# Two attentions of a four-layer kernel under another table of slots

## The chip, the cores and the metric

The kernel runs on one core of a Trainium2 chip, in one launch. The metric is the device time of one execution in microseconds (us). Before the change the median of three runs is 3009.08 us (3008.83 to 3013.89).

## The reference

The model takes x of shape 2 x 1024 x 256 and a context of 2 x 154 rows of 256, and runs four layers, each an attention and then a feed-forward with experts. Every part is added to x with a gate, tanh of a scalar:

```
x = x + tanh(g_xattn[1]) * _L1_xattn_ref(ctx_1024, _layernorm(x), mask, ...)
...
x = x + tanh(g_xattn[3]) * _L3_xattn_ref(_layernorm(x), ctx_1024, ...)
```

The change touches the attentions of layer 1 and layer 3 alone. Both have queries from the 1024 rows of a batch, and 1178 keys (1024 rows of the batch and 154 of the context), heads of 64, a softmax over the keys, a product with the values, and an output product that is summed over the heads. Layer 1 has 4 heads, normalises queries and keys of each head, and masks context keys. Layer 3 has 16 heads:

```
q = split_heads(xn @ Wq);  k, v = xn @ Wkv;  mem = split_heads(memories @ Wm)
k = concatenate([k, mem]);  v = concatenate([v, mem])
attn = softmax(q @ k.T * 64 ** -0.5)
out = merge_heads(attn @ v) @ Wo + bo
```

## The kernel before, in words

Both attentions share one class, `Attention`, and one set of functions (lines 1841 to 2372). Work goes by units. A unit is one pair of heads of one batch: layer 1 has 4 units, layer 3 has 16 (8 pairs, two batches; even units are batch 0, with u = 0, odd ones batch 1, with u = 1). A unit has 40 slots, n = 0 to 39: two blocks of 512 queries, by 10 chunks of up to 128 keys, by two heads. Two slots, one for each head, make a "pair".

In each slot TensorE multiplies one chunk of keys with the 512 queries in two matmuls (L2068 and L2069, the second a correction for the rounding of the first and the subtraction of the row's maximum) into one of two banks, and ScalarE takes the exponent of it (L2118). VectorE adds the exponents up over the chunks ("sums", L2250), and after every few pairs (a "group") TensorE multiplies the kept exponents with the values (L2056, 12 to 20 matmul records in a row). Kept exponents have `pairs_kept` places, so an exponent waits for the sum that frees its place (L2109).

Around this main line other work is laid into slots by the tables `L1_PLAN` and `L3_PLAN` (lines 1824 to 1838):

- `own` and `ahead`: 16 "maxima" a unit. TensorE makes the scores of 128 queries with all keys (L2013, in layer 1 with a mask matmul L2015), and VectorE reduces them to a maximum (L2203, function `largest`). There is one set of three banks for this, so scores m wait until maximum m-1 is read (L2006). The first 13 of the next unit's maxima are made ahead, the last three in their own unit.
- `side`: side products, through two banks of their own. `nA` and `nB` turn the maxima; `t0` and `t1` sum the exponents over partitions (L1952), for block 0 of this unit and block 1 of the one before; `o0` to `o3` are the output products of the unit before (L1959); `e0`, `e1` are those of the last unit. In layer 3, `q0`, `q1`, `k0`, `k1`, `kc`, `v0` to `v4` are the projections for the next unit (L2756, L2748).
- `sums`: the slot in which VectorE adds up each pair (41 is slot 1 of the next unit).
- `keep_after`: the slot of a block at which ScalarE takes the finished output block off its bank (L2134). `invert_after`: so many slots after `t0` or `t1` VectorE inverts the totals (L2208). `last_t0`: the slot of `t0` in the last unit.

Each engine runs its own program, in order, and they meet through semaphores only. In each pair TensorE first multiplies the keys of both slots, then does the side products and scores of both slots, then a group's products with the values (`attention_pe`, L2038). In each slot VectorE first handles the side products, then the inverse of the totals, then the maximum, then the sums (`attention_dve`, L2212). The inverse first waits until the totals have been moved by DMA (L2207).

SyncE issues all DMAs of the attentions from one queue. Its order within a unit is written out in `attention_sync` (L2288) and isn't part of the tables: copies of the next unit's queries and keys (`double_parts`, L2328), then the moves of totals for `t1` (`move_totals`, L2258), then, in layer 3, `extra("v4")`, then the moves for `t0`, then `extra("o3")`:

```
        double_parts(sp, a, unit + 1, 1 - u)
    move_totals(sp, a, uses, "t1", number(unit, -1), 1)
    if extra is not None:
        extra("v4")
    move_totals(sp, a, uses, "t0", number(unit, 0), 0)
```

In even units of layer 3 `extra("v4")` waits until TensorE has finished the side product `v4` and then loads the next pair of heads' weights, in four DMAs of 128 KB (L2790, L2791); the last even unit has nothing more to load. In odd units it does nothing. `move_totals` issues two DMAs of 2 KB, waits for the inverse on VectorE, writes it to HBM, and reads it back spread over partitions; GpSimd then scales the block with it (L2280), which `o0` to `o3` wait for.

Of the kernel before, what the change touches and what calls it, by code (L numbers as in the profile page):

```python
# [1808 lines left out]
class Plan:  # L1809
# [13 lines left out]

L1_PLAN = Plan(
    groups=(3, 3, 4), pairs_kept=5,
    side=dict(t1=7, nB=10, o0=12, o1=16, o2=24, t0=29, o3=32, nA=33, e0=37, e1=38),
    own=(2, 4, 7),
    ahead=(9, 10, 12, 14, 18, 23, 27, 28, 31, 32, 32, 35, 38),
    sums=(6, 7, 10, 13, 16, 16, 22, 22, 22, 23, 27, 28, 34, 36, 37, 37, 39, 41),
    keep_after=5, invert_after=6, last_t0=25)  # L1830

L3_PLAN = Plan(
    groups=(5, 5), pairs_kept=8,
    side=dict(q0=1, q1=3, k0=4, k1=5, kc=6, v0=8, t1=9, o0=10, nB=11, v1=14, v2=17, o1=18, v3=25, v4=27, t0=29, nA=31, o2=34, o3=37, e0=38, e1=39),
    own=(2, 4, 7),
    ahead=(9, 10, 12, 14, 17, 20, 22, 26, 28, 31, 33, 35, 38),
    sums=(9, 11, 12, 14, 17, 17, 20, 20, 25, 26, 29, 30, 31, 33, 37, 39, 39, 39),
    keep_after=4, invert_after=4, last_t0=29)


class Attention:
# [1506 lines left out]
```

## Time and profile before

| | us |
|---|---|
| median of three runs | 3009.08 |
| the profiled execution | 3013.07 |
| its span, first to last instruction | 3011.3 |
| TensorE busy / VectorE busy / ScalarE busy in the span | 2703.1 / 1862.9 / 1127.3 |
| start of layer 1's first unit, of its last unit | 422.8, 626.0 |
| start of layer 3's first unit, of its last unit | 1581.8, 2566.1 |

A unit starts where its first L2068 starts. Each of the units between the first and the last takes 65 us, in both layers. A busy share of TensorE is no measure of its peak, since matmuls overlap and their ends are modelled; what counts in these stages is the idle time ahead of an instruction and what ended it.

### The profile page before, as it was taken

How to read it: one execution, taken by the hardware profiler on the slowest of the kernel's cores; microseconds unless marked ns; L12 is line 12 of the kernel's file. 1: busy time of each engine (PE TensorE's matmuls, PEld its weight loads, DVE VectorE, ACT ScalarE, POOL GpSimd, SP SyncE). 2: the span in 40 equal slices, each digit the busy share in tenths (PEclk: the TensorE clock that was granted, in tenths of full speed). 3: DMA queues.
4: the chain of work that ended last, by engine and by line, in shares of the span. 5: the costliest groups of instructions: out<-in, count | busy, mean ns of one | idle time of the engine just before them, and what ended most of it. 6: DMA issues, size and time to landing. Idle time of an engine off the chain costs nothing. (4 is left out here: it accounts for less than half of the span.)

```text
span 3011.3 us, 44072 instructions
## 1 busy us (share of the span) xinstructions
PE 2703.1 (90%) x13516; PEld 1937.5 (64%) x13517; DVE 1862.9 (62%) x3076; ACT 1127.3 (37%) x2323; POOL 534.6 (18%) x614
## 2 busy tenths in 40 slices
PE   5797769995998798999969999999999999888997
PEld 4697445544887587999945555665555655456665
DVE  4412568876554535434467888888888888773443
ACT  1232544541321114444434554554554554421111
POOL 0133110000444010000020000000000000017776
PEclk9698769995999788999979999999999999989999
DMA  1343011102232101000011111111111111026655
GB/s 43 109 146 113 16 31 23 26 12 95 84 106 77 60 1 57 28 14 14 1 26 32 27 43 22 35 27 27 35 32 36 26 32 23 13 72 168 157 148 114
DMA packets 151851, 161.99 MB, mean 54 GB/s; under 512 B 40594, under 2 KB 121334, under 8 KB 151478
## 3 DMA queue, kind: packets, MB, share of 16 engines
q1 hardware_dynamic: 114038, 102.40, 12.3%
q0 software_dynamic: 21280, 34.11, 4.8%
q10 hardware_dynamic: 16416, 24.12, 2.3%
q8 instruction: 49, 0.80, 0.1%
q14 instruction: 68, 0.56, 0.1%
HBM read 114.16 MB, written 27.51 MB: 47 GB/s over the span
## 5 line engine op out<-in xcount | busy, mean ns | idle before, releaser
L2118 ACT ACTIVATE l3a_pt<-l3a_banks 128x512 f32<-128x512 f32 (+2 forms) x640 | 360.5, 596 | 379.4 <-PE l3a_banks L2069 372.7
L2203 DVE TENSOR_REDUCE l3a_maxima<-l3a_banks 128x1 f32<-128x1178 f32 x256 | 352.2, 1377 | 116.4 <-PE l3a_banks L2013 115.0
L2250 DVE TENSOR_TENSOR l3a_sums<-l3a_sums,l3a_pt 128x1024 f32<-128x1024 f32 (+2 forms) x288 | 358.3, 1244 | 11.5 <-ACT l3a_pt L2118 2.9
L2068 PE MATMUL l3a_banks<-l3a_q,l3a_k 128*128 128x512 f32 (+2 forms) x640 | 289.4, 452 | 3.6 <-ACT l3a_pt L2118 2.0
L2056 PE MATMUL l3a_banks<-l3a_pt,l3a_v 128*64 128x512 f32 (+2 forms) x1280 | 288.9, 597 | 0.0
L2069 PE MATMUL l3a_banks<-l3a_q,l3a_k 72*128 72x512 f32 (+5 forms) x640 | 253.4, 396 | 0.0
L2280 POOL TENSOR_TENSOR l3a_out_t<-l3a_out,l3a_shared 128x512 f32<-128x512 f32 x32 | 47.1, 1472 | 1016.5 <-DMA l3a_shared<-l3a_inverse 1016.5
L2013 PE MATMUL l3a_banks<-l3a_k,l3a_q 128*128 128x512 f32 (+1 forms) x768 | 203.1, 373 | 14.2 <-DVE l3a_maxima L2203 14.2
L2056 PEld LDWEIGHTS l3a_banks<-l3a_pt,l3a_v 128*64 128x64 f32 (+2 forms) x1280 | 86.1, 136 | 167.6 <-issue 151.1
L2068 PEld LDWEIGHTS l3a_banks<-l3a_q,l3a_k 128*128 128x128 f32 (+2 forms) x640 | 115.7, 181 | 120.0 <-issue 59.7
L2013 PEld LDWEIGHTS l3a_banks<-l3a_k,l3a_q 128*128 128x128 f32 x768 | 140.0, 192 | 70.8 <-DVE l3a_maxima L2203 33.1
L3020 POOL DMA_INDIRECT out_dram<-l3f_y_rows,l3f_token_index x96 | 147.7, 1538 | 43.5 <-issue 31.1
L1705 DVE TENSOR_TENSOR l2f_hidden_lo<-l2f_hidden,l2f_hidden_hi 128x512 fp32r<-128x512 f32 x128 | 88.4, 692 | 100.8 <-ACT l2f_hidden L1634 100.8
L1013 PE MATMUL l1f_p_h<-l1f_xt_tile,l1f_w 128*128 128x128 f32 x1184 | 142.2, 279 | 7.1 <-issue 6.2
L1013 PEld LDWEIGHTS l1f_p_h<-l1f_xt_tile,l1f_w 128*128 128x128 f32 x1184 | 137.9, 195 | 14.6 <-issue 14.2
L3116 PE MATMUL l3f_p_h<-l3f_xt,l3f_w 128*128 128x320 f32 x512 | 144.7, 436 | 1.2 <-DVE l3f_xt L3278 1.2
L1633 ACT ACTIVATE l2f_hidden_hi<-l2f_p_h,l2f_b_pair 128x512 fp32r<-128x512 f32 x128 | 89.3, 698 | 150.3 <-PE l2f_p_h L1582 140.8
L1596 PE MATMUL l2f_p_y<-l2f_w_hi,l2f_hidden_lo 128*128 128x256 f32 x512 | 144.7, 283 | 0.0
L1596 PE MATMUL l2f_p_y<-l2f_w_hi,l2f_hidden_hi 128*128 128x256 f32 x512 | 144.6, 282 | 0.0
L1596 PE MATMUL l2f_p_y<-l2f_w_lo,l2f_hidden_hi 128*128 128x256 f32 x512 | 143.5, 280 | 0.0
L2069 PEld LDWEIGHTS l3a_banks<-l3a_q,l3a_k 72*128 72x128 f32 (+5 forms) x640 | 116.7, 182 | 20.1 <-issue 6.7
L2756 PE MATMUL l3a_side<-chip_xt,l3a_w 128*128 128x512 f32 x256 | 126.0, 617 | 2.9 <-ACT chip_xt L146 2.0
(583 smaller groups left out, 5387.1 us busy)
## 6 DMA issues: line engine op xcount, KB each, us to landing
l3f_w<-in_L_ffn_w SPq DMA_DIRECT2D x96, 256.0 KB, 3.8
l0f_w<-in_L_ffn_W ACTq DMA_DIRECT2D x12, 1024.0 KB, 6.6
l1f_w<-in_L_ffn_W ACTq DMA_DIRECT2D x18, 512.0 KB, 4.5
l2f_w<-in_L_ffn_w SPq DMA_DIRECT2D x16, 512.0 KB, 4.5
l3a_q<-l3a_q SPq DMA_DIRECT2D x64, 128.0 KB
l3a_k<-l3a_k SPq DMA_DIRECT2D x64, 128.0 KB, 2.3
l3a_shared<-l3a_inverse SPq DMA_DIRECT2D x64, 128.0 KB, 3.0
l0f_w<-in_L_ffn_W SPq DMA_DIRECT2D x4, 1024.0 KB, 7.4
```

Source lines behind the costliest of these rows:

```text
L1013: ins = pe.matmul(p_h[:, bank, (f % 2) * P:(f % 2 + 1) * P], w[:, u, c, f * P:(f + 1) * P], xt_tile[:, c * P:(c + 1) * P], start=c == 0, s ...
L1596: ins = pe.matmul(p_y[:, bank, half * D:(half + 1) * D], h[:, n % 2, f, j * P:(j + 1) * P], a[:, u, 1, f * D:(f + 1) * D], start=f == 0 an ...
L2013: ins = pe.matmul(banks[:, c, 0:end - at], lhs, a.k1[:, u, h, at:end], start=True, stop=not masked)
L2056: pe.matmul(a.o_bank[h * HEAD:(h + 1) * HEAD, :], project.values(unit, u, c, h), a.pt[0:rows, a.pt_slot(u, 2 * pair + h), :], start=c == 0 ...
L2068: pe.matmul(a.st_bank[0:rows, n % 2, :], a.k1[:, u, h, row:row + rows], a.q1[:, u, h, queries], start=True, stop=False)
L2069: pe.matmul(a.st_bank[0:rows, n % 2, :], a.k2[second, u, h, row:row + rows], a.q2[second, u, h, queries], start=False, stop=True).then_inc ...
L2118: act.activation(a.pt[0:rows, a.pt_slot(u, n), :], a.st_bank[0:rows, n % 2, :], ACT.Exp, bias=bias, scale=scale).then_inc(a.exped, 1)
L2203: dve.tensor_reduce(a.maxima[:, m:m + 1], banks.rearrange("p a b -> p (a b)")[:, 0:KEYS], AX.X, ALU.max).then_inc(a.maxed, 1)
L2250: dve.tensor_tensor(total, total, a.pt[0:rows, slot:slot + 2, :].rearrange("p h q -> p (h q)"), ALU.add).then_inc(a.summed, 1)
L2756: ins = pe.matmul(out, w[:, k, c, :], source[:, c, at:at + out.shape[1]], start=c == 0, stop=c == DC - 1)
L3020: pool.indirect_dma_start(sums, bass.IndirectOffsetOnAxis(token_index[0:n, u, j:j + 1], 0), y_rows[0:n, u, j, :], None, bounds_check=TOKEN ...
L3116: ins = pe.matmul(p_h[:, k + f, 0:CAP], w[:, u, c, f * P:(f + 1) * P], xt[:, c, u * CAP:(u + 1) * CAP], start=c == 0, stop=c == DC - 1)
```

## The change

Only the two tables change. `groups` and `pairs_kept` stay as they are, and so does every function.

```
 L1_PLAN = Plan(
     groups=(3, 3, 4), pairs_kept=5,
-    side=dict(t1=7, nB=10, o0=12, o1=16, o2=24, t0=29, o3=32, nA=33, e0=37, e1=38),
-    own=(2, 4, 7),
-    ahead=(9, 10, 12, 14, 18, 23, 27, 28, 31, 32, 32, 35, 38),
-    sums=(6, 7, 10, 13, 16, 16, 22, 22, 22, 23, 27, 28, 34, 36, 37, 37, 39, 41),
-    keep_after=5, invert_after=6, last_t0=25)
+    side=dict(o0=2, t1=7, nB=10, o1=11, o2=20, o3=29, t0=31, nA=35, e0=35, e1=37),
+    own=(0, 2, 6),
+    ahead=(8, 12, 14, 16, 18, 19, 20, 23, 27, 28, 30, 33, 36),
+    sums=(6, 6, 12, 15, 17, 18, 19, 19, 22, 25, 25, 27, 31, 33, 34, 36, 41, 41),
+    keep_after=2, invert_after=4, last_t0=23)
 
 L3_PLAN = Plan(
     groups=(5, 5), pairs_kept=8,
-    side=dict(q0=1, q1=3, k0=4, k1=5, kc=6, v0=8, t1=9, o0=10, nB=11, v1=14, v2=17, o1=18, v3=25, v4=27, t0=29, nA=31, o2=34, o3=37, e0=38, e1=39),
-    own=(2, 4, 7),
-    ahead=(9, 10, 12, 14, 17, 20, 22, 26, 28, 31, 33, 35, 38),
-    sums=(9, 11, 12, 14, 17, 17, 20, 20, 25, 26, 29, 30, 31, 33, 37, 39, 39, 39),
-    keep_after=4, invert_after=4, last_t0=29)
+    side=dict(q0=0, q1=1, o0=2, k0=3, k1=5, kc=7, t1=9, nB=10, o1=14, v0=17, v1=21, o2=23, v2=25, v3=26, t0=27, o3=29, nA=31, v4=35, e0=36, e1=39),
+    own=(1, 2, 7),
+    ahead=(11, 13, 14, 18, 21, 22, 25, 26, 28, 30, 33, 35, 38),
+    sums=(4, 7, 9, 12, 14, 19, 20, 20, 21, 27, 28, 31, 34, 35, 38, 38, 38, 41),
+    keep_after=2, invert_after=6, last_t0=25)
```

A row of a window (rows 1 and 7) has the stretch, its length, the busy us and instructions of TensorE, its weight loads, VectorE, ScalarE and GpSimd, TensorE's granted clock, the DMA share and GB/s. A row of a timeline has start, us, engine, line, what is done, and in brackets the idle time ahead of it with what ended it. A row of waits has the total us, the times and the longest.

## Rows read from the trace of the kernel before

**Rows 1.** Windows: one unit of layer 1, one of layer 3, layer 3's loop.
```profile
495.87:560.93 65.06, 59.74 (x253) 33.19 (x252) 55.16 (x55) 32.42 (x59) 2.71 (x2) 0.95 0.11 27
...
1980.61:2045.68 65.07, 64.72 (x296) 38.73 (x295) 54.47 (x55) 33.24 (x65) 3.04 (x3) 1.00 0.14 34
...
1655.47:2566.05 910.58, 905.62 (x4119) 541.94 (x4117) 762.97 (x757) 463.47 (x897) 41.21 (x29) 1.00 0.13 31
```

**Rows 2.** TensorE's waits in layer 3's loop: total us, times, longest.
```profile
PE l3a_banks L2013 <- DVE l3a_maxima L2203: 5.0, 14, 0.4
```

**Rows 3.** TensorE's waits in layer 1's units 1 and 2, 495.87 to 625.95.
```profile
PE l1a_banks L2013 <- DVE l1a_maxima L2203: 6.7, 6, 1.5
PE l1a_banks L2068 <- ACT l1a_pt L2118: 3.9, 6, 0.9
```

**Rows 4.** Timeline of even unit 6 of layer 3 from v4: start, us, engine, line.
```profile
2028.81 1.04 PE L2748 MATMUL l3a_side<-l3a_w,chip_ctxt 128*78 128x128 f32 x8
...
2030.04 0.39 SPq L2730 DMA_DIRECT2D l3a_w<-in_L_xattn_Wq  x1
...
2031.59 0.42 SPq L2730 DMA_DIRECT2D l3a_w<-in_L_xattn_Wm  x1
...
2032.98 1.16 SPq L2261 DMA_DIRECT2D l3a_totals<-l3a_sums  x2
...
2039.06 0.18 DVE L2208 RECIPROCAL l3a_totals<-l3a_totals 128x8 f32<-128x8 f32 x1
2039.27 0.37 SPq L2263 DMA_DIRECT2D l3a_inverse<-l3a_totals  x1
...
2044.54 1.29 POOL L2280 TENSOR_TENSOR l3a_out_t<-l3a_out,l3a_shared 128x512 f32<-128x512 f32 x1 [23.27 <-DMA l3a_shared<-l3a_inverse]
2044.80 0.35 SPq L2733 DMA_DIRECT2D l3a_wo<-in_L_xattn_Wo  x1
```

**Rows 5.** SyncE's waits, 1650 to 2500: total us, times, longest.
```profile
SPq L2730 <- PE l3a_side L2748: 62.5, 6, 10.8
```

**Rows 6.** DMA issues (median to landing), tiles l3a_totals and l3a_maxima (min/median/max), 1650 on.
```profile
l3a_totals<-l3a_sums SPq DMA_DIRECT2D x52, 2.0 KB, 2.1
...
DMA to landing us min/median/max: 1.5/2.0/2.9
...
L2203 DVE TENSOR_REDUCE l3a_maxima<-l3a_banks x226: 1331/1384/1386, 1650.0 to 2563.7; 128x1 f32<-128x1178 f32 x113
```

**Rows 7.** Windows at layer 3's end and ahead of layer 2's feed-forward; columns as rows 1.
```profile
2625.00:2628.00 3.00, 1.08 (x4) 0.23 (x4) 1.67 (x1) 0.00 (x0) 0.00 (x0) 0.86 0.00 0
2628.00:2631.00 3.00, 0.48 (x1) 0.50 (x2) 2.38 (x2) 0.00 (x0) 0.00 (x0) 0.50 0.00 0
2631.00:2634.00 3.00, 3.00 (x8) 2.02 (x6) 1.37 (x3) 0.00 (x0) 0.00 (x0) 0.51 0.00 0
...
1130.00:1134.00 4.00, 0.00 (x0) 0.00 (x0) 2.40 (x9) 0.00 (x0) 0.00 (x0) 0.76 0.01 2
1134.00:1138.00 4.00, 0.06 (x1) 0.07 (x1) 2.58 (x15) 0.00 (x0) 0.00 (x0) 0.50 0.32 45
...
1142.00:1146.00 4.00, 4.00 (x22) 4.00 (x21) 3.36 (x11) 3.49 (x11) 0.00 (x0) 0.53 0.35 110
```

**Rows 8.** Timeline of layer 1's unit 1, slots 32 and 33, and its clock.
```profile
552.30 0.81 PE L2013 MATMUL l1a_banks<-l1a_k,l1a_q 128*128 128x512 f32 x3 [1.49 <-DVE l1a_maxima L2203]
...
550.00:555.00 5.00, 3.51 (x18) 1.89 (x18) 3.75 (x4) 0.04 (x1) 0.00 (x0) 1.00 0.00 0
```

**Rows 9.** Timeline of layer 1's unit 1: casts, output products, sums, copy, values.
```profile
505.67 1.26 ACT L2643 CAST l1a_k<-l1a_k_t 64x512 fp32r<-64x512 f32 x2
506.96 0.59 ACT L2134 COPY l1a_out<-l1a_banks 128x512 f32<-128x512 f32 x1
...
521.22 1.02 PE L1959 MATMUL l1a_side<-l1a_wo,chip_xn 128*128 128x256 f32 x4
522.07 1.20 DVE L2250 TENSOR_TENSOR l1a_sums<-l1a_sums,l1a_pt 128x1024 f32<-128x1024 f32 x1
```

**Rows 10.** TensorE's waits at layer 3's end, 2616 to 2640.
```profile
PE l3a_side L1952 <- DVE l3a_sums L2250: 2.3, 1, 2.3
```

## The prediction

> **What bounds the kernel now.** I read the windows of single units first. In layer 3's loop a unit takes 65.0 us with TensorE busy for 64.7 of them at a granted clock of 1.00, its upper level, 2.4 GHz; VectorE is busy for 54.5 and ScalarE for 33.2 [rows 1]. Over the 14 loop units TensorE's idle time adds up to 910.58 - 905.62 = 5.0 us. The view of waits agrees: 5.0 us, 14 times 0.4 us, all before scores that wait for a maximum [rows 2]. So TensorE bounds layer 3; the table can win 5 us there at the most, and whatever holds TensorE up is paid in full. Layer 1 has no projections. Its units take 65.06 us with TensorE busy for 59.7 [rows 1], and the waits of units 1 and 2 are 6.7 us for maxima and 3.9 us for exponents, 5.3 us a unit [rows 3]. Next I read the timeline of an even unit of layer 3, since SyncE's order isn't in the table: `v4` ends, SyncE loads weights, then moves `t0`'s totals, then VectorE inverts them [rows 4]. SyncE's own waits show that it already stands waiting for `v4`, 62.5 us in 6 units [rows 5]. Before the change this costs nothing, as `v4` (slot 27) comes before `t0` (29).
>
> **The change, layer 3, even units.** In the new table `t0` is at 27 and `v4` at 35. SyncE still waits for `v4` ahead of `t0`'s totals. VectorE is to invert these at 27 + 6 = 33, where the wait for the totals stands ahead of maximum 10 (ahead, slot 33). Behind it in VectorE's queue are that maximum, the sum of slot 34, maximum 11 and the rest. TensorE, in the pair of slots 34 and 35, makes `v4` and then at once scores 11, which need maximum 10. So from `v4` to scores 11 TensorE waits for this chain:
>
> - `v4` ends at 2028.81 + 1.04 = 2029.85, the first weight load is issued at 2030.04: 0.19 us [rows 4].
> - Four weight loads, from 2030.04 to 2031.59 + 0.42 = 2032.01: 1.97 us [rows 4].
> - Two moves of totals take 1.16 us to issue [rows 4], so the second starts after about 0.6, and lands 2.1 us after its issue (1.5 to 2.9 with the next DMA counted in) [rows 6]: 2.7 us.
> - The inverse 0.18 [rows 4], the maximum 1.38 [rows 6], and 0.2 for the hop back to TensorE (as the one from TensorE to SyncE above): 1.76 us.
>
> The sum is 6.6 us. Bounds: 6.0 with the shortest landing, 7.4 with the longest. Nothing covers it, since TensorE has no other work in its order between `v4` and scores 11, and nothing gives it back, since it has 0.4 us of idle time in a unit. Seven units load weights (even units 0 to 12; unit 14 has no next pair): 7 x 6.6 = 46 us.
>
> What comes later in that chain has room. From the inverse to the end of GpSimd's scaling it is 2044.54 + 1.29 - 2039.06 = 6.8 us, and the output weights are issued 0.26 us after the scaling starts [rows 4], so `o0` could run some 12 us after `v4`. In the new table it stands in the next unit's slot 2, behind 6.6 us of waiting, three pairs' work and 4.5 us of products with values: about 20 us after `v4`.
>
> **The clock after such a stop.** At layer 3's end TensorE stands still for 4.3 us, from 2626.2 to 2630.5 (busy for the last 0.48 of the second window); the granted clock is 0.50 (1.2 GHz) from 2628 to 2634, so for 3.5 us after the restart [rows 7]. After the 8 us without work that end at 1138 it is still 0.53 in the window from 1142 to 1146 [rows 7], nearly 8 us on. After a stop of 1.49 us it stayed at 1.00 [rows 8]. A stop of 6.6 us lies between the first two: the half clock would cover 3.5 to 8 us of work, and costs half of that, 1.7 to 3.9 us. I take 2.0, near the stop of 4.3 us: 7 x 2.0 = 14 us, bounds 0 (if the clock holds, as after 1.49 us) and 27.
>
> The Trainium skill (TensorE: Matmul & The Clock Gate, HAM oscillation) says that a kernel whose waits for DMA leave TensorE idle restarts at the half clock each time. By that rule each of the seven stops pays; without it the sum is 14 us less, the second rival below. The rows at layer 3's end agree with it.
>
> **The rest of layer 3.** Loop units: laying the new table's work beside the old durations, VectorE carries about 5.6 us of the old unit into the new one (maximum 12 and three sums), then keeps `q0`, `q1` and reduces own maximum 13 while TensorE spends 4.3 us on the products with values. I find own scores 15 no longer late, and at most 0.4 us of waiting for `nB` at slot 10. All 5.0 us saved is one bound, 6 us lost the other; I take -3. First unit: eight own maxima stand in slots 0 to 7 there, and the new table puts `o0` and a sum (1.2 [rows 9]) ahead of the last of them: +1 (0 to +3). Last unit: one sum instead of three stands behind the last output product, and the 2.3 us wait for that sum [rows 10] gets shorter: -2 (-2.3 to 0).
>
> **Layer 1.** SyncE has no `v4` there, and the order `t1` (7), `t0` (31) fits its queue. In slots 2 to 6 ScalarE is the bound, with two casts a slot of 1.26 us together [rows 9]. `o0` (1.02 us [rows 9], 0.86 from start to start) goes from slot 12 into that stretch, where TensorE waits anyway: -0.86. The copy of the block, 0.59 [rows 9], leaves the stretch for slot 2, where ScalarE waits for the products with values; own scores 13 come in ahead of it in slot 0, +0.64: together about 0. Scores 9 and 10 in one slot, 32, cost 1.49 us [rows 8]; that goes. But scores 4 and 5 now stand in slots 18 and 19 of one pair, with two sums of 1.2 us [rows 9] laid between on VectorE: +1.4 to +3. In all -1 a unit (-4 to +3), for three units -3 (-12 to +9). The last unit has no scores ahead, and I put it at 0.
>
> **Sum.** 46 + 14 - 3 + 1 - 2 - 3 = 53 us. The profiled execution took 3013.07 (span 3011.3 and 1.8 around it), 4.0 above the median; with the change 3066 in its terms, and against the median of 3009.08 it is 3062.
>
> **The rivals.**
> - *Forecast*, the stop and the half clock: 3062. Chance 0.60.
> - *The stop without the half clock.* For it: short stops at full clock, as above. Against: each row of a stop of over 4 us. 3062 - 14 = 3048. Chance 0.23.
> - *SyncE's delay runs on into the odd unit*, so that `o0` in slot 2 waits for GpSimd or for the output weights too. Against it stand the 8 us of room above. If that room is gone, about 5 us more in 7 units: 3097. Chance 0.05.
> - *The other side, faster.* The place is VectorE's wait in slot 33. If VectorE comes there later than the totals land, 4.9 us after `v4` ends, the wait is free. For it: its 54.5 us of work are packed late in the unit, as three sums in slot 38 show. Against: it is idle for 10 us of each unit, and in slot 30 of the new table it has no backlog. It decides from 4.9 us of backlog on. Layer 1 would then show its best, up to 5.3 us in three units (16), and layer 3 its 5: 3009 - 21 = 2988. Chance 0.06.
> - *No change.* Half of VectorE's wait covered, the clock held, and layer 1 some 12 better and layer 3 5 better: 23 - 17 = 6 us, within a measurement's reach. Chance 0.04.
> - That leaves 0.02 for what I haven't seen.
>
> **The numbers.** The likeliest case by itself: low 7 x 6.0 + 7 x 1.7 - 5 - 2 - 12 = 35, or 3044; high 7 x 7.4 + 7 x 3.9 + 6 + 3 + 9 = 97, or 3106, with all bounds at once. The second rival spreads by 10 about 3048, so the range starts at 3036; above 3088 all the upper bounds would have to meet, or the third rival be true. Range 3036 to 3088. Faster by over 0.2% (6 us, what a measurement of this kernel can tell from no change): 0.06; within: 0.04; slower: 0.90.
>
> **What would show it.** In the profile after, TensorE waits for maxima (L2013 after L2203) seven times for about 6.6 us, once in each even unit but the last; VectorE's L2208 shows an idle time of 7 us or more before it, released by a DMA; SyncE's L2261 follows right behind L2730; even units of the loop take about 73 us, odd ones 65, and the windows behind the stops show a clock under 1.00. Layer 1's units stay within 4 us of 65. The forecast is wrong if even units keep to 65 us, or if odd units grow by several us as well.

## The result, and the profile after

The changed kernel takes 3074.31 us (median of four runs, 3068.58 to 3078.52) against 3008.95 for the kernel before beside it: a ratio of 1.0218, interval 1.0201 to 1.0235. It is slower, by 65 us. The profiled execution of after is the quickest of its four: 3068.58 us, 55.5 more than the profiled execution of before (3013.07), and 55.5 is what the two traces can explain.

Windows of after, unit by unit: layer 3's first unit, units 1, 2, 3 and 14, then the last unit and what follows it up to 2690 (stretch, its length, busy us of TensorE, weight loads, VectorE, ScalarE and GpSimd, granted clock, DMA share, GB/s).

```profile
1573.53:1660.59 87.06, 73.86 (x290) 44.51 (x290) 55.50 (x54) 33.67 (x64) 2.18 (x2) 0.86 0.11 26
1660.59:1725.51 64.92, 64.61 (x296) 38.54 (x295) 54.54 (x54) 32.89 (x65) 2.53 (x3) 1.00 0.13 29
1725.51:1799.40 73.89, 67.41 (x296) 40.07 (x295) 54.62 (x54) 33.48 (x65) 3.59 (x3) 0.93 0.13 32
1799.40:1864.44 65.04, 64.73 (x297) 38.73 (x295) 54.55 (x54) 32.43 (x64) 2.77 (x2) 1.00 0.12 26
2555.68:2620.77 65.09, 64.79 (x296) 38.58 (x295) 54.54 (x54) 32.90 (x65) 3.11 (x3) 1.00 0.12 27
2620.77:2690.00 69.23, 59.01 (x236) 28.51 (x234) 48.11 (x55) 26.94 (x50) 3.50 (x3) 0.93 0.04 10
```

Read the lengths first. Odd units keep to 65 us, as in [rows 1]. Unit 14, the even unit that loads no weights, keeps to 65.09 too. Unit 2 takes 73.89; the other even units up to 12 take 73.0 to 73.8. Then compare busy time with length in unit 2: 73.89 - 67.41 = 6.5 us idle, and TensorE's busy time is 2.7 us longer than in [rows 1] for the same 296 matmul records, at a clock of 0.93.

The timeline of unit 2 from `v4` on (start, us, engine, line, what is done, idle time ahead of it and what ended that) answers to [rows 4]:

```profile
1786.15 1.03 PE L2748 MATMUL l3a_side<-l3a_w,chip_ctxt 128*78 128x128 f32 x8
...
1787.38 0.40 SPq L2730 DMA_DIRECT2D l3a_w<-in_L_xattn_Wq  x1
...
1788.94 0.42 SPq L2730 DMA_DIRECT2D l3a_w<-in_L_xattn_Wm  x1
1789.47 1.16 SPq L2261 DMA_DIRECT2D l3a_totals<-l3a_sums  x2
1792.13 0.20 DVE L2208 RECIPROCAL l3a_totals<-l3a_totals 128x8 f32<-128x8 f32 x1 [8.34 <-DMA l3a_totals<-l3a_sums]
1792.25 1.36 DVE L2203 TENSOR_REDUCE l3a_maxima<-l3a_banks 128x1 f32<-128x1178 f32 x1
...
1793.66 1.35 PE L2013 MATMUL l3a_banks<-l3a_k,l3a_q 128*128 128x512 f32 x3 [6.48 <-DVE l3a_maxima L2203]
...
1797.84 0.35 SPq L2733 DMA_DIRECT2D l3a_wo<-in_L_xattn_Wo  x1
```

The chain can be read down the page. `v4` ends at 1787.18. SyncE issues the four weight loads up to 1789.36, and the totals behind them at 1789.47. They land, and VectorE, idle for 8.34 us, inverts them at 1792.13. Maximum 10 follows, and at 1793.66 TensorE goes on, after 6.48 us. In [rows 4] the same SyncE instructions stand in the same order and hold up nobody. The output weights are issued at 1797.84, 10.7 us after `v4` ended, well ahead of `o0` in the odd unit.

The waits of TensorE from 1640 to 2640, and of SyncE from 1650 to 2600 (total us, times, longest), and what the totals' users waited for:

```profile
PE l3a_banks L2013 <- DVE l3a_maxima L2203: 45.4, 8, 6.5
PE l3a_banks L2068 <- ACT l3a_pt L2118: 2.7, 9, 0.3
...
SPq L2730 <- PE l3a_side L2748: 133.5, 6, 22.5
...
  DMA l3a_totals<-l3a_sums: 58.0, 7
```

The 5.0 us of [rows 2], in 14 small waits, have become 45.4 us. One of the 8 waits is the last unit's, 0.5 us; seven are stops. The SyncE row, 62.5 us in [rows 5], points to the cause: SyncE stands 22 us and more for `v4`, and the totals of `t0`, made in slot 27, cannot move until `v4` in slot 35 is done. VectorE waits 58.0 us in seven times for them.

Windows of 5 us across that stop, columns as above:

```profile
1785.00:1790.00 5.00, 2.19 (x15) 1.61 (x13) 0.00 (x0) 2.03 (x6) 0.00 (x0) 0.94 0.25 73
1790.00:1795.00 5.00, 1.34 (x4) 1.15 (x5) 2.61 (x3) 0.00 (x0) 0.00 (x0) 0.50 0.17 36
1795.00:1800.00 5.00, 5.00 (x14) 2.89 (x13) 2.88 (x3) 2.37 (x4) 1.28 (x1) 0.54 0.31 79
1800.00:1805.00 5.00, 5.00 (x16) 2.47 (x16) 4.75 (x5) 3.01 (x6) 0.00 (x0) 1.00 0.01 5
```

The clock falls to 0.50 (1.2 GHz) within the stop and is back at 1.00 by 1800, some 6 us after the restart at 1793.66. The stop's second price is work at half speed.

Layer 1, units 1 and 2 and their waits, answer to [rows 1, 3]:

```profile
495.45:560.03 64.58, 58.33 (x251) 32.85 (x251) 55.28 (x56) 32.49 (x59) 4.23 (x2) 0.97 0.11 26
560.03:625.40 65.37, 58.44 (x251) 33.78 (x251) 56.12 (x56) 32.39 (x59) 3.33 (x2) 0.97 0.12 26
...
PE l1a_banks L2068 <- ACT l1a_pt L2118: 7.3, 12, 1.2
PE l1a_banks L2013 <- DVE l1a_maxima L2203: 6.3, 6, 1.6
```

Nothing is won in these two units: they take 65 us as before, the waits for maxima fell by 0.4 us, and those for exponents rose by 3.4.

The whole difference: layer 3 from its first unit to the end of the span went from 1429.5 to 1493.4 us, +63.9. Of that the 14 loop units are 2620.77 - 1660.59 = 960.18 against 910.58, +49.6; the first unit 87.06 - 73.69 = +13.4; the last unit and the rest +0.9. All ahead of layer 3 together is 8.3 us shorter (it starts at 1573.53 against 1581.8): layer 1's attention, from its first scores to its last output product, 3.2 of it, and the rest in stretches that the change doesn't touch, 1.7 ahead of these scores and 3.4 between that attention and layer 3's first unit. So profiles differ by several us for no reason of the change.

### The profile page after: what moved, and what is told of

It is laid out like the page before. It is cut to its first block and busy times, and to the rows that moved or that the text cites. A ratio compares the mean times of both kernels' runs of the same rounds, so it can differ in the third digit from the quotient of the medians.

```text
span 3066.9 us, 44072 instructions
## 1 busy us (share of the span) xinstructions
PE 2710.4 (88%) x13516; PEld 1939.0 (63%) x13517; DVE 1864.2 (61%) x3076; ACT 1124.6 (37%) x2323; POOL 538.6 (18%) x614
## 5 line engine op out<-in xcount | busy, mean ns | idle before, releaser
L2118 ACT ACTIVATE l3a_pt<-l3a_banks 128x512 f32<-128x512 f32 (+2 forms) x640 | 354.2, 595 | 340.4 <-PE l3a_banks L2069 322.4
L2250 DVE TENSOR_TENSOR l3a_sums<-l3a_sums,l3a_pt 128x1024 f32<-128x1024 f32 (+2 forms) x288 | 351.1, 1219 | 9.6
L2068 PE MATMUL l3a_banks<-l3a_q,l3a_k 128*128 128x512 f32 (+2 forms) x640 | 296.3, 463 | 6.2 <-ACT l3a_pt L2118 4.5
L2013 PE MATMUL l3a_banks<-l3a_k,l3a_q 128*128 128x512 f32 (+1 forms) x768 | 209.8, 383 | 54.5 <-DVE l3a_maxima L2203 54.5
L2068 PEld LDWEIGHTS l3a_banks<-l3a_q,l3a_k 128*128 128x128 f32 (+2 forms) x640 | 118.0, 184 | 143.8 <-ACT l3a_pt L2118 65.4
```

Of the source, the lines that this page charges most:

```text
L2013: ins = pe.matmul(banks[:, c, 0:end - at], lhs, a.k1[:, u, h, at:end], start=True, stop=not masked)
L2068: pe.matmul(a.st_bank[0:rows, n % 2, :], a.k1[:, u, h, row:row + rows], a.q1[:, u, h, queries], start=True, stop=False)
L2118: act.activation(a.pt[0:rows, a.pt_slot(u, n), :], a.st_bank[0:rows, n % 2, :], ACT.Exp, bias=bias, scale=scale).then_inc(a.exped, 1)
L2250: dve.tensor_tensor(total, total, a.pt[0:rows, slot:slot + 2, :].rearrange("p h q -> p (h q)"), ALU.add).then_inc(a.summed, 1)
```

## The experiments

Theory S: SyncE's order, with `v4` put behind `t0`, makes seven stops, and each costs its idle time and a half clock. Rivals: the cost comes from VectorE's or the side products' new places (P), or the stop alone costs, whatever the clock does (no half clock, C0).

| | what runs | us (runs) | ratio to before | interval |
|---|---|---|---|---|
| e1 | after, `v4` back at 27 | 3024.32 (7) | 1.0053 | 1.0032 to 1.0073 |
| e2 | before, `v4` moved to 35 | 3075.58 (4) | 1.0223 | 1.0193 to 1.0254 |
| e3 | before, layer 1's new table alone | 3010.01 (10) | 1.0014 | 1.0000 to 1.0028 |
| e4 | after, TensorE kept busy in the stop | 3062.87 (4) | 1.0187 | 1.0158 to 1.0217 |
| e5 | after, layer 3's `invert_after` 8 | 3057.76 (4) | 1.0162 | 1.0134 to 1.0190 |
| e6 | after, layer 3's `invert_after` 10 | 3028.48 (5) | 1.0061 | 1.0037 to 1.0085 |
| e7 | e1, `o0` and two sums later | 3030.57 (1) | | |
| e8 | before, layer 1's new table with scores spread; layer 3's own scores 14 earlier | 3013.11 (12) | 1.0013 | 0.9997 to 1.0029 |
| e9 | e1, projections' old places | 3033.05 (1) | | |
| e10 | after, totals ahead of weights in SyncE's queue | 3038.08 (4) | 1.0095 | 1.0060 to 1.0129 |

e1 to e4 ran beside runs of before with a median of 3004.98 us, e5 to e8 of 3011.05, e9 and e10 of 3009.85. So kernels are compared across these groups by ratio and by units, and the single times of e7 and e9 carry nothing.

**e1, only `v4` put back.**

```diff
 L3_PLAN.side, in after
-v4=35
+v4=27
```

> The changed kernel with one number of layer 3's table put back: v4 at slot 27 instead of 35, so that it comes just ahead of t0 as it did before. Theory A (SyncE stands waiting for v4 ahead of t0's totals, VectorE stands behind it, TensorE behind VectorE): the seven stops go, even units of layer 3's loop fall from 73 to 74 us to 65, and the time falls from 3074 to 3012 to 3018, since the first unit's slower start (5 us) stays. Rival B (the other new places of layer 3 lengthen the units by themselves): even units stay at 73 and the time stays above 3065.

Measured 3024.32, 6 us above the upper end of what was expected. Windows of the first unit and of unit 2, and TensorE's waits in the loop, 1657 to 2578:

```profile
1577.61:1657.60 79.99, 72.14 (x290) 43.55 (x290) 55.45 (x54) 33.61 (x64) 2.15 (x2) 0.89 0.12 28
1723.47:1789.23 65.76, 64.95 (x296) 38.56 (x295) 54.55 (x54) 33.03 (x65) 3.36 (x3) 1.00 0.15 34
...
PE l3a_banks L2013 <- DVE l3a_maxima L2203: 7.1, 14, 0.5
```

Even units fall from 73 to 65.8, as long as the odd ones, and the clock is 1.00: one side product's slot makes all seven stops. What remains is a small wait of 0.5 us in every unit: scores 11 in slot 35 now come too early for maximum 10, since `v4` no longer stands ahead of them. And the first unit stays long, 79.99 against 73.69 in before; e7 and e9 look for the reason.

**e2, the same edit on the kernel before.**

```diff
 L3_PLAN.side, in before
-v4=27
+v4=35
```

> The kernel before with one number changed: v4 at slot 35 instead of 27 in layer 3. Theory A: the whole of the loss in the loop comes back, seven stops with 8.0 to 8.8 us each, 56 to 62 us, so 3065 to 3071, and the first unit grows by its one stop alone. Rival B: the old places around it keep even units at 65 us, and the time stays within 6 us of 3009.

Measured 3075.58, +70.6 us beside its runs of before: as slow as the whole change, with all else as in before. It lies above the 3065 to 3071 expected. Units 2 and 3, and TensorE's waits from 1660 to 2637:

```profile
1730.13:1804.87 74.74, 67.42 (x296) 40.05 (x295) 54.69 (x55) 33.25 (x65) 3.13 (x3) 0.95 0.13 31
1804.87:1870.68 65.81, 64.94 (x296) 38.55 (x295) 54.28 (x55) 32.97 (x65) 2.60 (x2) 1.00 0.12 28
...
PE l3a_banks L2013 <- DVE l3a_maxima L2203: 50.8, 34, 6.5
```

The stop is the same 6.5 us. The excess shows in the odd units, which have no stop: 65.8 against 65.0. `v4` was also the work that lay ahead of the scores in the pair of slots 28 and 29, and without it TensorE waits 0.5 us there (at 1854.65), beside the old 0.4 us (at 1822.37). e1 and e2 together settle S against P.

**e3, layer 1's new table alone.**

```diff
 L1_PLAN, in before
...
-    own=(2, 4, 7),
+    own=(0, 2, 6),
...
-    keep_after=5, invert_after=6, last_t0=25)
+    keep_after=2, invert_after=4, last_t0=23)
```

> The kernel before with layer 1's new table alone. From the two profiles layer 1's attention takes 284.8 us instead of 288.0, so theory A says 3006, between 3000 and 3012. Rival C (part of the loss of the runs after, whose median is 5.7 us above the profiled one, sits in layer 1, where scores 4 and 5 stand in slots 18 and 19 of one pair): 3012 to 3018.

Measured 1.0014 (1.0000 to 1.0028): no gain that these runs can show. The profiled execution does have 284.6 us for layer 1's attention, as after has (284.8, against 288.0 in before), but the runs don't follow it. In the profiles the length of these units goes with the clock that they are granted. The same unit 2 under the same table in e1, where it was 1.00 instead of after's 0.97:

```profile
563.87:626.62 62.75, 56.83 (x250) 32.54 (x251) 54.94 (x56) 32.39 (x59) 4.15 (x2) 1.00 0.13 27
```

62.75 us against 65.37 under one and the same table: a difference that is no smaller than what the table moves. Of the nine profiles with this table four (e1, e4, e6, e9) have unit 2 at 1.00 and 62.7 us, five (after, e3, e5, e7, e10) at 0.97 and 64.3 to 65.4.

**e4, TensorE kept busy through the stop.** Behind `v4` in the seven even units, 22 matmuls into the exponents' banks, whose results are overwritten by the next chunk; their wait is for exponents that are through by then.

```diff
+    def keep_busy(n):
+        pe.wait_ge(a.exped, unit * SLOTS_OF_UNIT + (n + 1 + 2))
+        for i in range(22):
+            pe.matmul(a.st_bank[:, i % 2, :], a.k1[:, u, 0, 0:P], a.q1[:, u, 0, 0:BLOCK], start=True, stop=True)
...
+                if name == "v4" and u == 0 and not (isinstance(unit, int) and unit > 0):
+                    keep_busy(n)
```

> The changed kernel with 22 matmuls of 512 columns (5.1 us) into the banks of the exponents, laid behind v4 in the seven even units that stop; their results are overwritten by the next keys. TensorE waits as long for maximum 10 but is busy meanwhile. Theory A with the half clock (6.5 us of waiting and 1.5 to 2.3 us of half clock behind it): the clock stays at 1.00, even units fall by 1.5 to 2.3 us to about 71.5, and the time falls by 10 to 16 us to 3058 to 3064. Rival D (the clock costs nothing there, and the rest over 6.5 us is ScalarE's exponents behind the stop): within 4 us of 3074.

Measured 3062.87. Unit 2, the matmuls and the scores behind them in that unit's timeline:

```profile
1722.63:1794.43 71.80, 70.20 (x319) 42.68 (x317) 54.57 (x54) 32.97 (x65) 2.56 (x2) 1.00 0.13 31
...
1784.28 5.26 PE L2075 MATMUL l3a_banks<-l3a_q,l3a_k 128*128 128x512 f32 x22
1790.85 0.80 PE L2013 MATMUL l3a_banks<-l3a_k,l3a_q 128*128 128x512 f32 x3 [1.30 <-DVE l3a_maxima L2210]
```

The chain through SyncE is as long as before, so the unit still takes 71.80 instead of 65. But the clock stays at 1.00, and the unit is 1.2 to 2.1 us shorter than after's 73.0 to 73.9. That parts the two terms: some 6.9 us (71.80 - 64.9) for the stop and 1.2 to 2.1 for the half clock, and C0 falls. Over seven units that is 8 to 15 us. By the ratios, 1.0218 and 1.0187, it is 0.0031 or 9.3 us, which lies in it; as the two intervals touch, it is the units and the clock that carry this reading.

**e5 and e6, the inverse later.** If VectorE's wait ahead of maximum 10 is what passes SyncE's delay on, a later slot for the inverse must take the stop away with both `v4` and SyncE as they are.

```diff
 L3_PLAN, in after
-invert_after=6
+invert_after=8
```

In e6 it is 10.

> The changed kernel with invert_after=8 instead of 6 in layer 3, so that VectorE's wait for t0's totals stands in slot 35, behind maximum 10 and ahead of maximum 11. SyncE's order is as in the changed kernel. Theory A: scores 11 no longer wait; scores 12 (slot 38) do. TensorE has scores 11 and the keys of slots 36 to 39 ahead of them, some 2.4 to 3.0 us, so the stop shrinks from 6.1 to 3.2 to 4.0 us; even units fall from 73.0 to 73.9 to 68 to 70, and the time to 3042 to 3056. Rival F (the stop comes from SyncE's late move by itself, through the scaled block that o0 needs in the next unit's slot 2, wherever VectorE waits): even units stay at 73 or the odd ones grow.

> The same with invert_after=10: the wait for the totals stands in slot 37, behind maximum 11. Theory A: only maximum 12 and the next unit's first entries come late, and TensorE has the keys of a new unit and two projections (4.4 us) ahead of own scores 13; the stop goes, even units take 65 to 66.5 us, odd units as before, and the time falls to 3018 to 3032. SyncE still waits for v4 at slot 35, so it is the place of VectorE's wait that decides. Rival F: as above, 3060 or more.

TensorE's waits in the loop, of e5 and then of e6, and units 2 and 3 of e5:

```profile
PE l3a_banks L2013 <- DVE l3a_maxima L2203: 26.7, 7, 4.1
...
1719.76:1789.62 69.86, 65.45 (x296) 38.96 (x295) 55.40 (x54) 33.30 (x65) 2.70 (x2) 0.98 0.14 33
1789.62:1856.20 66.58, 66.27 (x296) 39.56 (x295) 55.36 (x54) 32.52 (x64) 3.34 (x2) 0.97 0.12 27
```

```profile
PE l3a_side L1959 <- POOL l3a_out_t L2280: 6.4, 14, 1.2
```

The waits for maxima in the loop go from 44.9 us (the 45.4 above without the last unit's) to 26.7 in e5 and to a single one of 0.5 in e6. e6 measured 3028.48, as expected; its price is a new wait of 6.4 us in 14 times, since the block is scaled later and `o2` in slot 23 of the next unit now stands for GpSimd. e5 measured 3057.76, above its 3042 to 3056: the stop moved to the end of the even unit, so the half clock reached into the odd unit, 66.58 at 0.97 (its seven odd units take 66.4 to 67.0). Odd units that grow were a sign of Rival F too, but TensorE has no wait for the scaled block in them.

**e7 and e9, the first unit.** In after it starts slowly, well ahead of its stop. Windows of its first two 20 us, in before, in e1, and in e9 (columns as above):

```profile
1581.78:1601.78 20.00, 16.96 (x43) 9.69 (x43) 9.98 (x11) 9.33 (x16) 0.00 (x0) 0.81 0.14 32
1601.78:1621.78 20.00, 16.86 (x79) 10.61 (x80) 14.98 (x16) 7.03 (x15) 0.00 (x0) 1.00 0.11 25
```

```profile
1577.61:1597.61 20.00, 15.31 (x44) 9.23 (x45) 10.47 (x12) 9.10 (x15) 0.00 (x0) 0.84 0.17 39
1597.61:1617.61 20.00, 17.64 (x53) 9.07 (x54) 14.86 (x15) 5.69 (x11) 0.00 (x0) 0.71 0.08 17
```

```profile
1580.71:1600.71 20.00, 16.70 (x49) 9.95 (x50) 12.38 (x13) 10.26 (x17) 0.00 (x0) 0.89 0.17 39
1600.71:1620.71 20.00, 16.72 (x64) 9.13 (x63) 13.94 (x15) 6.04 (x13) 0.00 (x0) 0.83 0.08 17
```

My step had put the first unit's loss down to `o0` and a sum ahead of the last own maximum (theory G); the rival, H, to the projections' new places and the clock. e7 moves what G blames:

```diff
 L3_PLAN, in e1
-o0=2
+o0=8
-    sums=(4, 7, 9, 12, 14, 19, 20, 20, 21, 27, 28, 31, 34, 35, 38, 38, 38, 41),
+    sums=(9, 9, 9, 12, 14, 19, 20, 20, 21, 27, 28, 31, 34, 35, 38, 38, 38, 41),
```

> The kernel of the run with v4 at 27, and with o0 at slot 8 instead of 2 and the first two sums at slot 9 instead of 4 and 7 in layer 3. To be read from the length of layer 3's first unit: 73.7 us before, 80.0 with v4 at 27. Theory G (my step: o0 and a sum ahead of the last own maximum on VectorE make the start of that unit late): it falls to 75 to 78. Rival H (the new places of the projections beside the eight own maxima stop TensorE for longer and bring it to the half clock): it stays at 79 to 81.

Its first unit took 82.00 us at a clock of 0.89, longer than e1's 79.99 and longer than either theory had put (G 75 to 78, H 79 to 81). Nothing in it speaks for G. e9 moves what H blames:

```diff
 L3_PLAN.side, in e1
-q0=0, q1=1, k0=3, k1=5, kc=7
+q0=1, q1=3, k0=4, k1=5, kc=6
```

> The kernel of the run with v4 at 27, with q0, q1, k0, k1, kc of layer 3 at slots 1, 3, 4, 5, 6, as before the change. To be read from layer 3's first unit: 73.7 us before, 80.0 with v4 at 27, 82.0 with o0 and the sums moved back. Theory H (the projections' places beside the eight own maxima cost it, with the half clock behind longer stops): it falls to 73 to 76 us with a granted clock over 0.93 in it. Rival I (the places of the projections are not it either; own maxima, nB and the ahead scores that follow are): it stays over 78 us.

The first unit took 76.19 us, 3.8 of the 6.3 us back, just outside the 73 to 76 that H had put, and at a clock of 0.93, not above. In before the second 20 us run at 1.00 and hold 79 matmul records, in e1 at 0.71 with 53, in e9 at 0.83 with 64. By itself this looks like H. But e10 (below) has the projections where e1 has them, and no stop in its first unit, and e3 has the old table of layer 3. Their first units, e10 and then e3:

```profile
1581.92:1658.39 76.47, 68.52 (x290) 42.33 (x290) 55.45 (x54) 33.58 (x64) 2.42 (x2) 0.93 0.10 23
1580.13:1655.91 75.78, 68.99 (x289) 42.83 (x290) 55.28 (x55) 33.63 (x64) 2.69 (x2) 0.93 0.13 30
```

The same start of the unit takes 79.99 us in e1 and 76.47 in e10, which has 0.83 and 64 records in its second 20 us, just as e9 has; the old start takes 73.69 in before and 75.78 in e3. So e9's 3.8 us may be the clock of that execution as well, and H is not shown. Of the 6.3 us the new table may have cost as little as 0.7 (76.47 - 75.78); its share, and what keeps the clock down for longer, stay open. (e9's loop units are 66.6 us, so its places are no better for the loop.)

**e8, an attempt at a gain.** The new layer 1 table with scores 4 to 7 spread, and layer 3's own scores 14 a slot earlier, at 3 instead of 4:

```diff
 L1_PLAN, new table
-ahead=(8, 12, 14, 16, 18, 19, 20, 23, 27, 28, 30, 33, 36),
-sums=(6, 6, 12, 15, 17, 18, 19, 19, 22, 25, 25, 27, 31, 33, 34, 36, 41, 41),
+ahead=(8, 12, 14, 16, 19, 21, 23, 25, 27, 28, 30, 33, 36),
+sums=(6, 6, 12, 15, 17, 20, 22, 22, 24, 26, 27, 28, 31, 33, 34, 36, 41, 41),
 L3_PLAN, old table
-own=(2, 4, 7),
+own=(2, 3, 7),
```

> The kernel before with layer 1's new table, in which scores 4 to 7 are spread from slots 18, 19, 20, 23 to 19, 21, 23, 25 and the sums behind them follow (20, 22, 22, 24, 26, 27, 28), and with own scores 14 of layer 3 at slot 3 instead of 4. If the pair of scores in slots 18 and 19 is what eats layer 1's gain, its loop units fall from 65 to 60.5 to 63 us; if own scores 15 of layer 3 wait because maximum 14 is late, its loop units fall from 65.0 to 64.4 to 64.8. In all 9 to 20 us faster than before, a ratio of 0.993 to 0.997. If neither is so, the ratio is 0.999 to 1.003.

A miss: 1.0013 (0.9997 to 1.0029), no gain. In layer 3 TensorE's waits in the loop became these (1650 to 2580):

```profile
PE l3a_banks L2068 <- ACT l3a_pt L2118: 3.6, 14, 0.3
PE l3a_banks L2013 <- DVE l3a_maxima L2203: 1.5, 1, 1.5
```

The 14 waits for maxima of [rows 2] are gone but for one, and 14 for exponents stand in their place; the units stay at 65.08 us. In layer 1 the waits for maxima are 5.3 us in 8 times, where after has 6.3 in 6, and units 1 and 2 take 63.8 and 64.7 us, not 60.5 to 63.

**e10, SyncE's order changed, both tables as in after.**

```diff
 attention_sync, in after
     move_totals(sp, a, uses, "t1", number(unit, -1), 1)
+    move_totals(sp, a, uses, "t0", number(unit, 0), 0)
     if extra is not None:
         extra("v4")
-    move_totals(sp, a, uses, "t0", number(unit, 0), 0)
-    if extra is not None:
         extra("o3")
```

> The changed kernel, both tables as they are (v4 at 35), with SyncE's order changed: t0's totals are moved ahead of the wait for v4 and the weight loads. Theory A: SyncE's order alone makes the stops, so even units fall from 73.0 to 73.9 to 65 to 66 us. The weights are then loaded after the scaled block's chain (some 5.5 us behind the inverse) and land about 4.3 us later, so q0 in slot 0 of the odd units may wait 1 to 2.5 us for them. Time 3012 to 3034. Rival B (the late v4 itself holds the even units up): they stay above 70 us.

Measured 3038.08, 4 us above the upper end. Units 2 and 3, and TensorE's waits from 1640 to 2600:

```profile
1725.01:1790.00 64.99, 64.69 (x296) 38.62 (x295) 54.54 (x54) 32.94 (x65) 3.54 (x3) 1.00 0.12 27
1790.00:1859.36 69.36, 66.57 (x296) 39.11 (x295) 54.62 (x54) 32.88 (x65) 3.87 (x3) 0.98 0.14 34
...
PE l3a_side L2755 <- DMA l3a_w<-in_L_xattn_Wm: 13.9, 7, 2.5
```

The even unit is at 64.99 us with `v4` still in slot 35: two entries swapped in SyncE's queue take the whole stop away, which shows S by itself. But the weights now come after the whole move of the totals, and TensorE waits for them in the odd unit, seven times, 2.0 us on average. Behind four of these waits the clock falls (odd units of 68.7 to 69.4 us at 0.98), behind the other three it stays at 1.00 (66.6 to 67.4 us), and not by their length: these windows follow a wait of 1.86 us and one of 2.24 us.

```profile
2193.40:2196.00 2.60, 2.60 (x3) 1.06 (x4) 2.26 (x2) 0.99 (x2) 0.00 (x0) 0.52 0.01 3
2327.40:2330.00 2.60, 2.58 (x6) 1.25 (x7) 1.94 (x2) 1.25 (x3) 0.00 (x0) 1.00 0.00 1
```

Neither order of the two suits this table: either the totals are late or the weights are.

No kernel here beats the one before.

## Why the prediction was right, and where its steps missed

The forecast was 3062 with a range of 3036 to 3088, and a chance of 0.90 for slower. The measured 3074 is in it, by the mechanism forecast, 12 us above the point.

- **The stop** was priced at 6.6 us and took 6.1 to 6.5 in the trace. Its terms in unit 2: 0.20 to the first weight load (0.19 forecast), 1.98 for the four loads (1.97), 2.8 from there to the inverse, hop between the issues included (2.7), and 1.5 for inverse, maximum and hop (1.76). Seven even units, and unit 14 free of it, as forecast. e1, e2 and e10 show the place of the cause, e5 and e6 the way that it takes, through VectorE's wait.
- **The half clock** was put at 2.0 a unit; after against e4 gives 1.2 to 2.1 by the units, and 9.3 / 7 = 1.3 by the ratios. By the rows it was right to go by the nearest stop, 4.3 us, instead of the longer one. The Trainium skill (TensorE: Matmul & The Clock Gate, HAM oscillation) describes a matmul kernel whose TensorE goes back to its half clock at each wait for a DMA. For the stops of 6.5 us the traces agree, with 0.50 and 0.54 across the one shown, and with 1.00 in e4 where only the idle time was filled; of e10's shorter waits for weights only four of seven do.
- **Layer 3's loop** was to win 3 us beside the stops. The seven odd units won 0.4 us in all. Stop, half clock and loop together were 46 + 14 - 3 = 57; the loop's 49.6 and the first unit's stop (13.4 less 5.9 ahead of slot 34) make 57.1.
- **The first unit's start** was mis-sized: +1 (0 to +3), where 5.9 us were lost. The step asked what stood ahead of the last own maximum; with that moved away, in e7, the unit got no shorter. What it left out is the clock: before, the first 20 us of that unit run at 0.81 and the next at 1.00; with the new table, in after as in e1, they run at 0.84 and 0.71. In e10, with the same start, they run at 0.90 and 0.83, and 3.1 us are lost instead of 5.9 by slot 34, though TensorE's waits for maxima are no shorter there (7.6 us, 7.1 in after). How much of the 5.9 us is the table's is not shown.
- **The last unit** was put at -2 and came out at +0.9 with the tail. The wait for the sum of [rows 10] fell from 2.3 to 1.7 us only, and 0.7 us for GpSimd's scaling and 0.5 for a maximum came in its place.
- **Layer 1** was put at -3 (-12 to +9), and the profiled attention is 3.2 us shorter, but not where the forecast had it: that the sum came out is luck. The three units that were to win 1 us each came out at +1.8, -0.5 and +0.4. The last unit, put at 0, won 4.3 us (69.4 to 65.1, from its first L2068 to the last output product), 2.2 of them as TensorE's wait for the last sum (L1952) fell from 2.6 to 0.4. Within units 1 and 2 the parts have the signs that were forecast and other sizes: by slot 16 they gain 2.6 and 4.4 us (forecast: 0.86), from there to slot 22, past scores 4 and 5, they lose 5.3 and 7.9 (forecast: 1.4 to 3), and behind slot 32 they gain 3.3 (forecast: 1.49). e3 says that the whole isn't a gain one can measure: 1.0014.
- **The median.** Against the profiled execution the forecast was 3066, and 3068.58 was measured. The step from there to the median missed: I took 4.0 us off, as in before, but after's profiled execution is its quickest, 5.7 us below its median. That is 9.7 of the 12 us. In after's four runs the time rises as the mean granted clock falls: 3068.58 at 0.925, 3073.03 at 0.923, 3075.59 at 0.922, 3078.52 at 0.920. What sets the clock from run to run stays open.

The rivals: without the half clock 3048, refuted by e4. SyncE's delay running into the odd unit, refuted by odd units of 65 us. The faster case asked for a backlog of 4.9 us on VectorE; it stood idle 8.3 us instead.

## What to carry to other kernels

A table of slots for one engine has to be read against every queue whose order is written down elsewhere: if the item that stands first in a DMA queue is given a later slot than the one behind it, the queue holds that one back, and whoever needs it stops. Where an engine waits for a DMA, look at what its own queue holds behind that wait: here it was a maximum that TensorE needed at once, and putting the wait two slots later took two fifths of the stops' time away, four slots later all of it, at the price of small waits for GpSimd. And price a stop of an engine that bounds the stage with the clock behind it, from rows of stops of like length in the same trace; for waits of some 2 us such rows can show either outcome, as e10's do.

## What the runs showed of the hardware

Twenty-two matmuls of no use, 5.26 us of them in a gap that was 6.48 us without, kept the granted clock at 1.00 where it was 0.50 without them, and the unit became shorter although TensorE did more work.

A wait of 1.86 us in e10 was followed by the half clock (0.52), one of 2.24 us of the same kind by the full one (1.00): the length of a short wait alone doesn't tell.

The granted clock moves stretches whose work is the same: one layer 1 unit took 62.75 us at 1.00 and 65.37 at 0.97 under one table, and layer 3's first unit, with the same start and no stop, took 79.99 us at 0.89 in e1 and 76.47 at 0.93 in e10. Gains of 2 us a unit can't be told there from one profile; only many runs, as the ten of e3, tell.
